# All expert tiles written out, tile offsets read four at a time, and another order of ScalarE's copies in the second mixture

**Profile.** One profiled execution on the slowest core, in us unless ns is written; L12 is line 12 of the kernel. 1 busy time (PEld: TensorE's weight loads), 2 busy tenths in 40 slices (PEclk: granted clock), 3 DMA queues, 4 the chain that ended last, 5 costly groups with the idle time before them and its releaser, 6 DMA issues. The chain is left out here.

```text
span 1293.5 us, 19248 instructions
## 1 busy us (share of the span) xinstructions
PE 1011.3 (78%) x4202; PEld 600.3 (46%) x4203; DVE 949.7 (73%) x2311; ACT 741.7 (57%) x1636; POOL 837.4 (65%) x604
## 2 busy tenths in 40 slices
PE   5887966389999968888888979897775308888893
PEld 4665745267877723233333333333223305555562
DVE  6999999543333437999999989999997535555673
ACT  4778665265555578776758576766531106666641
POOL 3333258757247275989898978878772467637576
PEclk9999889599999989999999899898897559999997
DMA  9994012346335343344444444343540016635445
GB/s 265 160 151 144 2 11 24 33 60 92 67 73 88 69 83 103 121 149 136 139 152 147 138 129 149 117 162 122 173 147 0 29 48 92 99 81 98 91 76 100
DMA packets 140461, 133.26 MB, mean 103 GB/s; under 512 B 14578, under 2 KB 121698, under 8 KB 140258
## 3 DMA queue, kind: packets, MB, share of 16 engines
q1 hardware_dynamic: 107106, 115.55, 33.7%
q0 software_dynamic: 33280, 16.86, 11.8%
HBM read 98.66 MB, written 31.60 MB: 101 GB/s over the span
## 5 line engine op out<-in xcount | busy, mean ns | idle before, releaser
L1858 POOL TENSOR_TENSOR ss_HC<-ss_Hs,ss_Cb 128x512 f32<-128x512 f32 x256 | 325.7, 1367 | 81.0 <-PE ss_Y L1608 62.4
L1608 PE MATMUL ss_Y<-ss_HC,g_ident 128*128 128x512 f32 x512 | 268.0, 640 | 48.3 <-POOL ss_HC L1858 40.7
L1902 DVE TENSOR_TENSOR_SCAN ss_Hs<-ss_dA,ss_dBu 128x512 f32<-128x512 f32 x256 | 297.2, 1203 | 7.4 <-ACT ss_dA L1768 7.4
L846 POOL DMA_INDIRECT rows<-m_XS,g_slot x128 | 180.7, 1412 | 68.1 <-issue 36.3
L1768 ACT ACTIVATE ss_dA<-ss_delta,g_A 128x510 f32<-128x510 f32 x256 | 168.1, 712 | 72.2 <-DVE ss_Hs L1902 72.0
L1147 PE MATMUL m_x_UP<-g_m_w,m_x_gT 128*128 (+1 forms) x532 | 193.1, 469 | 4.4 <-issue 3.6
L1608 PEld LDWEIGHTS ss_Y<-ss_HC,g_ident 128*128 128x128 f32 x512 | 90.3, 196 | 210.7 <-POOL ss_HC L1858 154.3
L1894 DVE TENSOR_TENSOR ss_dBu<-ss_duP,ss_Bb 128x512 f32<-128x512 f32 x256 | 163.2, 684 | 11.0 <-DMA ss_Bb<-bc_rows 9.5
L1167 PEld LDWEIGHTS m_x_DP<-g_m_w,m_x_hT 128*128 128x128 f32 x908 | 121.3, 191 | 105.1 <-issue 75.0
L1167 PE MATMUL m_x_DP<-g_m_w,m_x_hT 128*128 (+1 forms) x908 | 144.5, 289 | 26.5 <-issue 8.5
L1127 POOL DMA_INDIRECT g_X<-out_rows,g_slot x64 | 99.9, 1560 | 62.6 <-DMA out_rows<-m_x_YO 40.2
(11 more groups left out here) (273 smaller groups left out, 1790.6 us busy)
## 6 DMA issues: line engine op xcount, KB each, us to landing
ss_Bb<-bc_rows SPq DMA_DIRECT2D x64, 512.0 KB, 5.0
ss_Cb<-bc_rows SPq DMA_DIRECT2D x64, 512.0 KB, 4.1
rows<-g_Z SPq DMA_DIRECT2D x2, 5031.0 KB, 53.6
m_x_G<-rows SPq DMA_DIRECT2D x156, 64.5 KB
out_rows<-m_x_YO SPq DMA_DIRECT2D x156, 64.0 KB
g_m_w<-in_w_up SPq DMA_DIRECT2D x1, 2816.0 KB, 10.8
g_m_b<-in_b SPq DMA_DIRECT2D x1, 2160.0 KB, 10.9
g_X<-in_x SPq DMA_DIRECT2D x4, 512.0 KB, 6.1
```

Source lines behind the costliest of these rows:

```text
L846: self.nc.gpsimd.indirect_dma_start(self.XG, bass.IndirectOffsetOnAxis(self.rt.slot[k][:, t:t + 1], 0), self.XS[:, t, :], None, compute_op ...
L1608: ins = nc.tensor.matmul(Yp[:, h, :], ident[:], HC[n % 2][:, h, :], start=False, stop=n == N - 1)
L1858: nc.gpsimd.tensor_tensor(HC[n % 2][:, h, :], Hs[n % 4][:, h, :], Cb[g % 2][:, n % 2, :], ALU.mult).then_inc(hc_ready.sem, 1)
L1902: v_.tensor_tensor_scan(Hs[n % 4][:, h, :], dA[n % NA][:, h, :, :].rearrange("p s t -> p (s t)"), dBu[:, h, :], 0.0, ALU.mult, ALU.add).th ...
```

**Old kernel.**

| what | value |
|---|---|
| median of three runs (lowest to highest) | 1294.46 us (1293.45 to 1295.04) |
| the profiled execution: time, span | 1295.3 us, 1293.5 us |
| busy in the span: TensorE, VectorE, ScalarE, GpSimd | 1011.3, 949.7, 741.7, 837.4 us |
| mean granted TensorE clock | 0.911 of full |
| first mixture: first and last product on VectorE (L1282) | 264.6 and 449.3 us |
| second mixture: first row fetch on the chain, first gather of the last half | 1062.03, 1226.41 us |
| share of the chain that ended last: VectorE's queue at L1014 | 3.3% of the span |
| 16 tiles of the second mixture with one turn of the loop (first product, L1289) | 1152.95 to 1184.52 us |
| TensorE busy, 1110 to 1140 us | 25.25 of 30 us |

**Reference program.**

```python
# first mixture (H = 352)
xn = rms_norm(x, norm_scale)
scores = jnp.einsum('bsd,ed->bse', xn, w_router)
_, ids = jax.lax.top_k(scores, 2)
c = jnp.take_along_axis(jax.nn.softmax(scores), ids, axis=-1)
val, gate = jnp.split(jnp.einsum('bsd,ehd->bseh', xn, w_up), 2, axis=-1)
y = jnp.einsum('bseh,edh->bsed', val * jax.nn.silu(gate), w_down)
out = jnp.sum(jnp.take_along_axis(y, ids[..., None], axis=2) * c[..., None], axis=2) + skip
...
# second mixture (H = 176), with biases and one shared expert for all tokens
def _expert(x, w1, b1, w3, b3, w2, b2):
    h = jax.nn.silu((x @ w1 + b1) * (x @ w3 + b3))
    return h @ w2 + b2
h = jax.nn.silu((jnp.einsum('td,edh->teh', xf, w1) + b1) * (jnp.einsum('td,edh->teh', xf, w3) + b3))
oe = jnp.einsum('teh,ehd->ted', h, w2) + b2
return (jnp.einsum('te,ted->td', rw, oe) + _expert(xf, sw1, sb1, sw3, sb3, sw2, sb2)).reshape(shape)
```

**Change tried.** Nothing of a mixture stays a loop: `walk` writes every step out, so all semaphore values, buffer numbers and row addresses are constants. `place_of` reads four entries of the offset table with one load into four registers that are kept for the whole walk, and uses each for its tile. In the second mixture ScalarE copies the turned hidden tile (`copy_h`) ahead of the next tile's silu; in the first one the order stays.

```diff
-            e = held.pop(t.name, None)
-            if e is None:
-                e = eng.value_load(table[0:1, ds(t.i, 1)], min_val=0, max_val=(E - 1) * step)
-            if not last:
-                held[t.name] = e
-            return e
+            if t.i not in held:
+                lo = t.i // 4 * 4
+                found = held["registers"][0:min(4, NT - lo)]
+                eng.load(found, table[0:1, lo:lo + len(found)])
+                for k, r in enumerate(found):
+                    held[lo + k] = eng.snap(r, min_val=0, max_val=(E - 1) * step)
+            return held.pop(t.i) if last else held[t.i]
...
+                held = {}
+                if eng is nc.tensor or eng is nc.vector and w.b is not None:
+                    held["registers"] = [eng.alloc_register(f"{tag}offset{k}") for k in range(4)]
+
                 def straight(first, end):
-                    held = {}
...
                 straight(0, U + LAG)
                 beside = None
-                at = U + LAG
-                for end in ([NT, NX] if n_shared else [NX]):
-                    full = 0 if end != NT and n_shared else (end - at) // R
-                    shared = end != NT
-                    if full > 0:
-                        with eng.Fori(0, full) as i:
-                            held = {}
-                            for q in range(R):
-                                step(lambda lag: Tile(at + i * R + (q - lag), (at + q - lag) % U, (at + q - lag) % R,
-                                                      shared, shared, None, q - lag), held)
-                        at += full * R
-                    if end != NX:
-                        straight(at, end + LAG + U)
-                        at = end + LAG + U
+                straight(U + LAG, NX - 2)
                 beside = closing
-                straight(at, NX + LAG)
+                straight(NX - 2, NX + LAG)
...
-                    if tile(4):
-                        silu(tile(4))
-                    if tile(5):
-                        copy_h(tile(5))
+                    if gated:
+                        if tile(4):
+                            silu(tile(4))
+                        if tile(5):
+                            copy_h(tile(5))
+                    else:
+                        if tile(5):
+                            copy_h(tile(5))
+                        if tile(4):
+                            silu(tile(4))
```

**After the run.** The kernel now needs 2.3% less time.

| what | before | after |
|---|---|---|
| median (lowest to highest), 4 runs each | 1293.95 us (1289.11 to 1295.04) | 1265.57 us (1262.61 to 1267.18) |
| ratio after/before, 95% interval | | 0.9767 (0.9735 to 0.9800) |
| span of the profiled execution | 1293.5 us | 1260.8 us |
| first mixture, first to last product on VectorE | 184.7 us | 177.7 us |
| A: second mixture, GpSimd's weight copy ahead of the second half's scatter to the first gather | 89.4 us | 77.2 us |

The kernel is 28.4 us faster by the medians and 32.7 us by the two profiles; the profiled execution after is the fastest of its four, and the one before, at 1295.3 us, lies above all four of its kernel. The start of stage A moved up by 7.9 us (1062.37 to 1054.46), A is 12.2 us shorter and B 13.4, C 0.8 longer: 32.7 in all.

The account below looks back on a forecast made before the run. VectorE's queue was taken to bound the second mixture, TensorE the first. The second mixture's 29 us (16 and at most 13.4) and the first's 6 or 7 made 36 us off 1294.5: 1259 us, between 1246 and 1275.

Parts of the forecast that it names:

- The first mixture: First mixture, bound by TensorE at 2.29 us a tile: four loop turns, about 1.6 us each, worth 6 or 7 us.
- The turns of the second mixture: Second mixture: 16 tiles with one turn took 31.57 us against 28.1, so four turns are worth 13 us.
- The pace of a tile: Second mixture, VectorE's queue: fewer reads and no semaphore sums free some 0.4 us; about 70 tiles gain 0.28 us, 20 in all.
- The limit that the prediction named behind it: Second mixture: TensorE, 25.25 of 30 us busy, is next after VectorE's queue, at an estimated 1.48 us a tile.
- The sentence on the order: ScalarE: the new order gives little alone, since ScalarE has idle time in each tile; no size given.
- The first half: Second mixture, first half: gives its 16 us, as GpSimd's gathers had 26.76 us in hand there.
- The second half: Second mixture, last half: gives at most 13.4 us, as GpSimd's gathers had only 13.41 us ahead of it.
- The sum: Whole kernel: 36 us off 1294.5, giving 1259 us.
- Slower code when written out: All engines stall on slower-arriving instructions: 0.4 us lost on each of 140 tiles, some 1315 us; slower by over 0.2%: 0.07.

**Why the prediction came out right in its sum and wrong in a cause.**

**The main cause** is that the loops are gone. With the steps written out, but one offset read a tile and ScalarE's silu ahead of its copy as before, the kernel took 1271.29 us beside 1298.42: 0.9799 of the time, where the whole change has 0.9767. The first mixture shortens by 7.0 us and the second, up to the last half's gathers, by 18.2. Most of the latter is at the turns of the loop: counted from the trace of the kernel before, the three tiles behind the loop's entry and behind each of its turns or its exit take 14.1 us more than 15 tiles at 1.755 us (3.6, 2.7, 2.7, 3.2 and 1.9). A turn is not dear by its branch: at 1143 us that took 0.06 us on VectorE's queue and 0.22 on TensorE's, and the queue's next entry came 0.24 and 0.06 us later. What the trace shows there instead is work done again: the offsets read ahead are dropped and read once more. TensorE made 186 reads for 156 tiles and VectorE 93 for 78, that is three more at each of five places in a mixture. VectorE's are not the price: with its reads left out of the loop, and the new order in it, the 15 tiles still took 39.2 us, where they had taken 40.4, and the first mixture, where VectorE reads nothing, pays for its turns too. That points to TensorE's queue: behind the turn at 1143 us it makes three reads one after another, and two of TensorE's products stand 0.69 and 1.01 us with no other engine to wait for. How much of it is the reads and how much the register sums between them, no run shows.

**The first mixture** was forecast at 6 or 7 us from four turns of 1.6 us; measured 7.0. Right in its sum; the trace has three turns of 1.5 to 1.8 us, with 1.4 at the loop's entry and 0.8 at its exit.

**The turns of the second mixture** were forecast at 13 us, from 31.57 us for 16 tiles against 28.1. Right, against 14.1.

**The pace of a tile** was the step that failed: reading the offsets four at a time, without sums of semaphore values, was to free some 0.4 us of VectorE's queue and so bring 1.76 us to 1.48. The pace became 1.49 us, but by the order on ScalarE (the copy of a tile's turned hidden values ahead of the next tile's silu), which the prediction gave little alone. Written out, the old order holds a tile at 1.73 us with one read a tile and with one in four; the new order makes it 1.50 and 1.49. In the old order the silu waits for VectorE's product, and the copy stands behind it, though its input has been there for 0.3 us and TensorE's down product needs it. So the figure came out by luck: the remedy it was credited to gives 0.03 us without the new order, and the new order happened to be part of the same change. The limit that the prediction named behind it was right: after the change TensorE is busy 20 of 20 us from 1150 to 1170. What misled is that two limits stood at almost one height. In the loop VectorE's queue ran 1.76 us a tile with each entry close behind the one before, so the order alone did nothing there (0.9979 of the time, interval 0.9943 to 1.0015, tiles at 1.75 us); with the order changed and VectorE's reads left out, with the sums behind them, the loop came to 1.60 to 1.68 us. The profile named the higher of the two, and 0.03 us below it lay the next. The sentence on the order was right for the order alone and blind for the order together with the rest. Writing out had taken VectorE below that pace by itself, at 0.3 us a read and with waits on constants: in the written-out kernel with the old order and one read a tile, VectorE's first sum of a tile, which adds the biases to the up product, waits 0.23 to 0.29 us for TensorE.

**The first half** was to give 16 us and gave 12.2. The prediction took the 26.76 us that GpSimd stood idle ahead of the first gathers as free, without asking what the last eight stores of the half stand behind. They stand, in SyncE's queue, behind the first row fetch of the second half, and that fetch waits for GpSimd's scatter of the second half's rows, which ends at 1119.1 us after the change: no store starts from 1109.30 to 1119.57. With half of those scatters left out the first gather came 8.0 us sooner, counted from where the scatter begins. **The second half** was to give at most the 13.41 us that GpSimd stood idle ahead of the last half's gathers; it gave 13.4.

**The sum** of 36 us compares with 32.7 in the profile and 28.4 in the medians. Of the shortfall, 4 us are the first half. The other 4 lie between the profiled executions and the medians: the profile before is of an execution 1.3 us above its median, the profile after of one 3.0 us below its own; what sets the executions apart stays open. The order itself, 0.24 us on each of 78 tiles, shortens the second mixture up to the last half's gathers by 6.5 to 7.7 us in the profiles, since GpSimd takes the rest. By the medians it is not resolved: 1271.45 us with the old order and reads by fours beside 1265.57 for the whole change, not run side by side, and 1271.29 beside 1269.68 on one chip, with one read a tile. The reads by fours are worth nothing that shows: over the same stretch 0.2 us with the old order and the wrong way, 0.9 with the new.

**Slower code when written out**, the prediction's strongest way to a slower kernel, did not show: written-out tiles of the first mixture take 2.29 us, as inside the loop. The instruction queue marked q8 moved 0.64 MB in place of 0.46, at 0.2% of the engines' time both times.

**What to carry to other kernels.**

When one engine's queue fills the period of a loop, find the period that the next engine would have alone before crediting the whole gap to the first: here the order of a silu and a copy on ScalarE held 1.73 us under a VectorE queue at 1.76, and neither writing the loop out nor the new order brought the pace down without the other. What a loop costs may be what its turns make the kernel do again; count the operation that repeats against the number of tiles. And an engine's idle time ahead of its next work can limit the gain or mislead about it: GpSimd's 13.41 us ahead of the last gathers were an exact cap, and its 26.76 us ahead of the first were not free, because stores stood behind a fetch that waited for GpSimd.

**What the runs showed of the hardware.**

A read of one offset into a register took 0.30 us (median 0.302 on TensorE's queue, 0.305 on VectorE's) and a read of four into four registers 0.33 and 0.34. The Trainium skill, "Runtime: NRT & Kernel Launch", Instruction fetch mechanics, gives about 200 ns a register even for bulk loads; by that figure, which the page has for register loads from HBM, four registers would take an estimated 0.8 us. The table here lies in SBUF, and for it the measured 0.34 decides.

At the turn of the loop at 1143 us, in the second mixture of the kernel before, the compare-and-branch took 0.05 us on SyncE and ScalarE, 0.06 on VectorE and 0.22 on TensorE. The Trainium skill, "Advanced Engine Details and Errata", Control Flow Timing, has about 108 ns for it; the trace lies on both sides of that.

In the kernel after TensorE pauses between the two halves of the second mixture, and that costs more than the pause's own length: TensorE is idle for 5.8 us, and the two intervals between tiles there, 8.29 and 2.67 us, are 8.0 us longer than two of 1.49. The windows of that kernel (us from the start, busy us of the engines with counts, then TensorE's granted clock, DMA share, GB/s):

```profile
1105.00:1115.00 10.00, 10.00 (x62) 7.14 (x60) 7.07 (x20) 8.22 (x35) 8.48 (x6) 1.00 0.64 94
1115.00:1121.00 6.00, 0.23 (x3) 0.00 (x0) 0.46 (x2) 0.62 (x2) 1.98 (x2) 0.79 0.33 44
1121.00:1124.00 3.00, 2.99 (x10) 2.48 (x11) 1.38 (x4) 0.75 (x3) 0.00 (x0) 0.50 0.52 132
1124.00:1127.00 3.00, 3.00 (x16) 2.09 (x15) 0.95 (x4) 2.02 (x9) 0.00 (x0) 0.77 0.35 87
```

TensorE had almost nothing to do for 6 us, and then ran the first tiles of the second half at a granted clock of 0.50, the lower of its two levels (1.2 GHz of 2.4): the first up product behind the pause takes 1.25 us where it takes 0.59 at 1126.22 us. With half of the scatters of the second half's rows left out there is no pause, and the clock stays at 1.00 from 1090 to 1125 us.
